# Attention scores from two float32r parts, two heads side by side in the rows of the array, in place of three bf16 parts

### What does this kernel compute?

```python
q = (x @ wq.T).reshape(B, T, H, D).transpose(0, 2, 1, 3)   # H = 16, D = 16
k = (x @ wk.T).reshape(B, T, H, D).transpose(0, 2, 1, 3)
v = (x @ wv.T).reshape(B, T, H, D).transpose(0, 2, 1, 3)
q, k, v = (_l2norm(q), _l2norm(k), _l2norm(v))
scores = jnp.einsum('bhqd,bhkd->bhqk', q, k) * tau[0]
scores = jnp.where(causal, scores, -jnp.inf)
p = jax.nn.softmax(scores, axis=-1)
out = jnp.einsum('bhqk,bhkd->bhqd', p, v)
```

### Which lines change?

q and k are split into two float32r parts, whose three products fill 48 columns of a slot of 64. Two heads lie side by side in 128 columns, so one turn carries both: each turn has four matmuls against a float32r identity in place of eight bf16 transposes, and its copy moves 512 float32 columns. The scores of even heads contract over partitions 0 to 63, those of odd heads over 64 to 127. The two masks of a diagonal pair come after both score matmuls. The number of turns stays 16.

```diff
-    Q_PARTS, K_PARTS = (0, 0, 0, 1, 1, 2), (0, 1, 2, 0, 1, 0)
+    Q_PARTS, K_PARTS = (0, 1, 0), (0, 0, 1)
+    SLOT = P // 2
...
-            q_slots, k_slots = (first_sb(name, [P, TILES * GH, P]) for name in ("q_slots", "k_slots"))
-            qT, kT = ([first_sb(name, [P, GH, T])] for name in ("qT0", "kT0"))
+            q_slots, k_slots = (first_sb(name, [P, TILES * GH, SLOT]) for name in ("q_slots", "k_slots"))
+            qT, kT = ([first_sb(name, [P, GH // 2, T])] for name in ("qT0", "kT0"))
...
+        two_heads = lambda slots, i, hp: slots[:, i * GH + 2 * hp:i * GH + 2 * hp + 2, :].rearrange("p x w -> p (x w)")
+        head_rows = lambda rows, a, h: rows[a][SLOT * (h % 2):SLOT * (h % 2) + SLOT, h // 2, :]
...
-                for part in range(3):
+                for part in range(2):
...
-                    if n in (6, 8, 10):
+                    if n in (6, 8):
                         part = (n - 6) // 2
...
                 def take_turn(g, a, n, bank):
                     dve.wait_ge(s_tr, g * TURNS + n + 1)
-                    dst = (qT, kT)[n // 2 % 2][a]
-                    dve.tensor_copy(dst[:, n // 4, (n % 2) * 1024:(n % 2 + 1) * 1024], banks[:, bank, :].bitcast(BF16)).then_inc(s_trev, 1)
+                    dst = (qT, kT)[n // 4 % 2][a]
+                    dve.tensor_copy(dst[:, n // 8, n % 4 * CHUNK:(n % 4 + 1) * CHUNK], banks[:, bank, :]).then_inc(s_trev, 1)
...
+                dve.tensor_copy(ident_r[:], ident[:])
                 dve.tensor_copy(ident_bf[:], ident[:]).then_inc(s_const, 1)
...
-                    buf = (q_slots, k_slots)[n // 2 % 2]
-                    for j in range(8):
-                        ins = pe.transpose(banks[:, bank, :].bitcast(BF16)[:, j * P:(j + 1) * P], buf[:, (n % 2 * 8 + j) * GH + n // 4, :], ident_bf[:])
+                    buf = (q_slots, k_slots)[n // 4 % 2]
+                    for j in range(CT):
+                        ins = pe.matmul(banks[:, bank, j * P:(j + 1) * P], two_heads(buf, n % 4 * CT + j, n // 8), ident_r[:], start=True, stop=True)
                     ins.then_inc(s_tr, 1)
...
                         for h in range(2):
-                            ins = pe.matmul(banks[:, 2 * (w % 2) + h, off:], kT[a][:, 2 * hp + h, kt * P:(kt + 1) * P],
-                                            qT[a][:, 2 * hp + h, qc * CHUNK + off:(qc + 1) * CHUNK], start=True, stop=kt < qc * CT)
+                            ins = pe.matmul(banks[:, 2 * (w % 2) + h, off:], head_rows(kT, a, 2 * hp + h)[:, kt * P:(kt + 1) * P],
+                                            head_rows(qT, a, 2 * hp + h)[:, qc * CHUNK + off:(qc + 1) * CHUNK], start=True, stop=kt < qc * CT)
+                        for h in range(2):
                             if kt >= qc * CT:
                                 ins = pe.matmul(banks[:, 2 * (w % 2) + h, off:off + P], ident_bf[:], later[:, 0, :], start=False, stop=True)
                         ins.then_inc(s_qk, 1)
```

More of the change, by code:

```diff
@@ L932, in first_sb @@
             def first_sb(name, shape):
-                return first.enter_context(nc.sbuf_tensor(name, shape, BF16))
-            q_slots, k_slots = (first_sb(name, [P, TILES * GH, P]) for name in ("q_slots", "k_slots"))
-            qT, kT = ([first_sb(name, [P, GH, T])] for name in ("qT0", "kT0"))
+                return first.enter_context(nc.sbuf_tensor(name, shape, F32R))
+            q_slots, k_slots = (first_sb(name, [P, TILES * GH, SLOT]) for name in ("q_slots", "k_slots"))
+            qT, kT = ([first_sb(name, [P, GH // 2, T])] for name in ("qT0", "kT0"))
         gu_raw, gu_hi, gu_lo = ([sb(f"{name}0", [P, DK, 2 * WIDTH], dt)[:]] for name, dt in (("gu_raw", F32), ("gu_hi", F32R), ("gu_lo", F32R)))
@@ L964, in attention_and_experts @@
         ident_bf = own_sb("ident_bf", [P, P], BF16)
+        ident_r = own_sb("ident_r", [P, P], F32R)
         ss = own_sb("ss", [P, 3 * TILES * GH])
@@ L968, in attention_and_experts @@
         v_pad = own_sb("v_pad", [P, 2, TILES, GH, 32])
-        qT.append(own_sb("qT1", [P, GH, T], BF16))
-        kT.append(own_sb("kT1", [P, GH, T], BF16))
+        qT.append(own_sb("qT1", [P, GH // 2, T], F32R))
+        kT.append(own_sb("kT1", [P, GH // 2, T], F32R))
         probs = own_sb("probs", [P, RING, GH, CHUNK])
@@ L1196, in _ @@
                 pool.memset(v_pad[:], 0.0).then_inc(s_half, 1)
-                pool.memset(k_slots[:, :, SPARE:], 0.0).then_inc(s_half, 1)
+                pool.memset(k_slots[:, :, SPARE:].bitcast(F32), 0.0).then_inc(s_half, 1)
                 pool.memset(later_f[:], 0.0).then_inc(s_half, 1)
-                pool.memset(q_slots[:, :, SPARE:], 0.0).then_inc(s_pads, 1)
+                pool.memset(q_slots[:, :, SPARE:].bitcast(F32), 0.0).then_inc(s_pads, 1)
                 pool.wait_ge(s_half, 4)
                 pool.memset(v_pad[:, :, :, :, HD:HD + 1], 1.0).then_inc(s_pads, 1)
-                pool.memset(k_slots[:, :, SPARE:SPARE + 3], 1.0).then_inc(s_pads, 1)
+                pool.memset(k_slots[:, :, SPARE:SPARE + 3].bitcast(F32), 1.0).then_inc(s_pads, 1)
                 for n in range(2):
@@ L1297, in stage @@
                         dve.tensor_tensor(v_pad[:, a].rearrange("p i h c -> p (i h) c")[:, :, 0:HD], rows_of(2), per_head(inv_of(2)), ALU.mult).then_inc(s_unit, 1)
-                    if n in (6, 8, 10):
+                    if n in (6, 8):
                         part = (n - 6) // 2
-                        dve.wait_ge(s_left, g * 2 + part) if part else dve.wait_ge(s_unit, (g + 1) * 3)
+                        dve.wait_ge(s_left, g + 1) if part else dve.wait_ge(s_unit, (g + 1) * 3)
                         for w, (buf, parts) in enumerate(((q_slots, Q_PARTS), (k_slots, K_PARTS))):
@@ L1304, in stage @@
                                     dve.tensor_copy(buf[:, :, at * HD:(at + 1) * HD], rows_of(w)).then_inc(s_slots, 1)
-                    if n in (7, 9):
-                        part = (n - 7) // 2
+                    if n == 7:
+                        part = 0
                         dve.wait_ge(s_slots, g * SLOT_WRITES + sum(x <= part for x in Q_PARTS + K_PARTS))
@@ L1309, in stage @@
                             at = parts.index(part)
-                            ins = dve.tensor_tensor(rows_of(w), rows_of(w), buf[:, :, at * HD:(at + 1) * HD], ALU.subtract)
+                            ins = dve.tensor_tensor(rows_of(w), rows_of(w), buf[:, :, at * HD:(at + 1) * HD].bitcast(F32), ALU.subtract)
                         ins.then_inc(s_left, 1)
@@ L1332, in row_maxima @@
                             dve.wait_ge(s_bneg, g * 3 + part + 1)
-                            dve.tensor_tensor(neg_max[:], neg_max[:], q_slots[:, :, SPARE + part], ALU.subtract).then_inc(s_bm, 1)
+                            dve.tensor_tensor(neg_max[:], neg_max[:], q_slots[:, :, SPARE + part].bitcast(F32), ALU.subtract).then_inc(s_bm, 1)
                     for n in range(2 * GH):
                         dve.wait_ge(s_btr, g * 2 * GH + n + 1)
-                        dve.tensor_copy(qT[a][:, n // 2, (n % 2) * 1024:(n % 2 + 1) * 1024], banks[:, n % 4, :].bitcast(BF16)).then_inc(s_bqT, 1)
-                    dve.memset(q_slots[:, :, SPARE:SPARE + 3], 0.0)
+                        dve.tensor_copy(qT[a][:, n // 4, n % 4 * CHUNK:(n % 4 + 1) * CHUNK], banks[:, n % 4, :]).then_inc(s_bqT, 1)
+                    dve.memset(q_slots[:, :, SPARE:SPARE + 3].bitcast(F32), 0.0)
+                dve.tensor_copy(ident_r[:], ident[:])
                 dve.tensor_copy(ident_bf[:], ident[:]).then_inc(s_const, 1)
@@ L1388, in _ @@
                 first_units()
-                for part in range(3):
+                for part in range(2):
                     first_slots(part)
-                    if part < 2:
-                        stage(0, 0, 7 + 2 * part)
+                    if part == 0:
+                        stage(0, 0, 7)
                 for n in range(TURNS):
@@ L1472, in rows_again @@
                         width = min((i + 1) * P - kc * CHUNK, CHUNK)
-                        ins = pe.matmul(banks[:, n % 4, 0:width], qT[a][:, h, i * P:(i + 1) * P], kT[a][:, h, kc * CHUNK:kc * CHUNK + width], start=True, stop=kc < i // CT)
+                        ins = pe.matmul(banks[:, n % 4, 0:width], head_rows(qT, a, h)[:, i * P:(i + 1) * P], head_rows(kT, a, h)[:, kc * CHUNK:kc * CHUNK + width], start=True, stop=kc < i // CT)
                         if kc == i // CT:
@@ L1480, in rows_again @@
                             pe.wait_ge(s_bqT, g * 2 * GH + n - 3)
-                        for j in range(8):
-                            ins = pe.transpose(banks[:, n % 4, :].bitcast(BF16)[:, j * P:(j + 1) * P], q_slots[:, ((n % 2) * 8 + j) * GH + n // 2, :], ident_bf[:])
+                        for j in range(CT):
+                            ins = pe.matmul(banks[:, n % 4, j * P:(j + 1) * P], two_heads(q_slots, n % 4 * CT + j, n // 4), ident_r[:], start=True, stop=True)
                         ins.then_inc(s_btr, 1)
```

### What did one profiled run look like?

How to read it: one execution, slowest core, us unless ns; L and a number is a source line. 1 busy time by engine, 2 the same in 40 slices (tenths; PEclk the granted TensorE clock), 3 DMA queues, 4 the chain that set the end, 5 groups by cost and what they waited for, 6 DMA issues and landing times. The chain is left out here.

```text
span 1674.7 us, 21084 instructions
## 1 busy us (share of the span) xinstructions
PE 1358.6 (81%) x7104; PEld 797.8 (48%) x7148; DVE 1039.4 (62%) x1565; ACT 827.3 (49%) x1146; POOL 610.3 (36%) x478
## 2 busy tenths in 40 slices
PE   4267686887787888774888997888887999999996
PEld 2022142343234434454434344332266888888886
DVE  3387995998699998137362643726466555455446
ACT  3567657756774662212485774866532222222221
POOL 3287787578667765020000000001122333233233
PEclk8676588898889898887999998999898999999998
DMA  5142442333143331000000000000042222222111
GB/s 169 48 153 95 161 140 82 124 131 122 69 141 123 130 124 67 0 21 0 2 1 2 2 2 3 1 28 5 3 116 70 78 88 92 86 78 75 56 63 57
DMA packets 67475, 117.63 MB, mean 70 GB/s; under 512 B 7712, under 2 KB 17184, under 8 KB 67360
## 3 DMA queue, kind: packets, MB, share of 16 engines
q1 hardware_dynamic: 67360, 116.19, 20.9%
HBM read 109.61 MB, written 6.55 MB: 69 GB/s over the span
## 5 line engine op out<-in xcount | busy, mean ns | idle before, releaser
L1251 ACT ACTIVATE probs<-banks 128x1024 f32<-128x1024 f32 (+3 forms) x320 | 269.1, 894 | 146.2 <-PE banks L1497 79.7
L551 DVE TENSOR_TENSOR_SCAN h<-decay,h_last,banks 128x512 f32<-128x512 f32 x256 | 324.9, 1270 | 0.9 <-ACT decay L312 0.9
L223 POOL TENSOR_TENSOR h<-h,c_rep 128x1024 f32<-128x1024 f32 x128 | 302.2, 2361 | 53.1 <-DVE h L551 45.1
L709 PE MATMUL banks<-du,pick 128*128 128x512 f32 x256 | 162.4, 662 | 94.7 <-DVE h L551 71.0
L1648 POOL TENSOR_TENSOR e_h_lo<-e_hid,e_h_hi 128x512 fp32r<-128x512 f32 x96 | 124.9, 1301 | 311.3 <-ACT e_h_hi L1675 311.3
L312 ACT ACTIVATE decay<-decay,a_rep 128x512 f32<-128x512 f32 x256 | 176.8, 717 | 98.5 <-DMA decay<-step_sizes 97.6
L541 DVE TENSOR_TENSOR banks<-banks,b_rep 128x512 f32<-128x512 f32 x256 | 174.0, 680 | 74.6 <-PE banks L709 73.9
L1668 ACT ACTIVATE e_silu<-banks 128x512 f32<-128x512 f32 x96 | 57.4, 598 | 310.4 <-PE banks L1819 310.4
L1710 DVE TENSOR_TENSOR e_gu<-e_silu,banks 128x512 f32<-128x512 f32 x96 | 66.0, 688 | 184.1 <-PE banks L1819 183.3
L1494 PE MATMUL banks<-qT,kT 128*128 128x512 bf16 (+3 forms) x596 | 158.3, 360 | 18.1 <-ACT probs L1251 12.9
L1507 PE MATMUL banks<-probs,v_pad 128*32 128x512 f32 (+3 forms) x1280 | 152.3, 550 | 0.0
(11 more groups left out here) (252 smaller groups left out, 2661.7 us busy)
## 6 DMA issues: line engine op xcount, KB each, us to landing
decay<-step_sizes SPq DMA_DIRECT2D x256, 256.0 KB
e_c_ring<-routing_weights SPq DMA_DIRECT2D x64, 192.0 KB, 2.9
e_c_ring<-routing_weights SPq DMA_DIRECT2D x64, 128.0 KB, 2.9
step_sizes<-v SPq DMA_DIRECT2D x4, 1024.0 KB, 4.9
e_c_ring<-routing_weights SPq DMA_DIRECT2D x64, 64.0 KB, 2.5
gu_raw<-in_gu_wT_dram SPq DMA_DIRECT2D x4, 768.0 KB, 4.8
e_gu_raw<-in_gu_wT_dram SPq DMA_DIRECT2D x4, 768.0 KB, 4.7
x_tok<-in_x_dram SPq DMA_DIRECT2D x4, 512.0 KB, 7.8
```

The lines of the kernel that those rows point to most:

```text
L223: pool.tensor_tensor(h[:, Q % HELD, j:j + 2, :], h[:, Q % HELD, j:j + 2, :], c_rep[:, c % 2:c % 2 + 1, :].broadcast_to([P, 2, CHUNK]), ALU ...
L551: dve.tensor_tensor_scan(h[:, Q % HELD, j, :], decay[:, K % DECAYS, :], banks[:, U + K % 4, :], h_last[:, column(K)], ALU.mult, ALU.add).t ...
L709: pe.matmul(banks[:, U + K % 4, :], pick[:, j % 2, i, :], du[:, s, j // 2, :], start=True, stop=True).then_inc(s_uf, 1)
L1251: act.activation(probs[:, u % RING, 2 * hp:2 * hp + 2, off:], banks[:, 2 * (w % 2):2 * (w % 2) + 2, off:], ACT.Exp).then_inc(s_exp, 1)
```

### How long did it take before?

| what | value |
|---|---|
| median of three runs | 1672.27 us |
| the profiled execution: its time, its span | 1676.48 us, 1674.7 us |
| TensorE (PE) busy | 1358.6 us, 81% |
| VectorE (DVE) busy | 1039.4 us, 62% |
| ScalarE (ACT) busy | 827.3 us, 49% |
| exponentials (L1251): first and last start | 803.4 us, 1221.6 us |
| exponentials: busy, idle time before them | 269.1 us, 146.2 us (released by PE) |
| score matmuls (L1494): busy; mean weight load | 158.3 us; 99 ns |
| weighted sums (L1507): busy | 152.3 us |
| granted TensorE clock over the span | 0.894 |

### Did it help?

Run time went up by 1.4%.

The changed kernel takes 1692.8 us (median of 4 runs, 1691.91 to 1707.51) against 1671.15 us before; the ratio is 1.0137, with a 95% interval from 1.0099 to 1.0175. The forecast was 1632 us, with 1617 to 1659 us as the range.

The account below looks back on a forecast made before the run. TensorE was taken to bound most of the attention loop; 19 us (turn units), 11 us (projection units), 9 us (other 88) and 4.5 us (ahead of the loop) made 43 us, counted as 40: 1632 us, range 1617 to 1659 us.

Parts of the forecast that it names:

- ScalarE waits for TensorE in the loop: Attention loop: ScalarE is not the bound; its exponentials wait 146.2 us for TensorE.
- Two heads overlap in the two halves of the array's rows: Loop's score products: number unchanged, but neighbours use different row halves; the gain is there only if two heads overlap.
- The overlap was to shrink a unit's four scores by 0.45 us: Loop units: overlap shrinks scores by some 0.45 us; a turn unit falls from 2.41 to about 2.0 us.
- the float32r spacing of 0.23 us: A float32r product of 512 columns follows the last after 0.23 us, about as bf16, so type alone brings nothing.
- the 30 us that the forecast had for units with transposes (19 us) and with a projection (11 us): Loop: 0.4 us in each of 48 turn units, 19 us; 0.45 us in each of 24 projection units, 11 us.
- Half the transposes, so half their time: Loop's turn units: the change leaves a turn's transposes at half the number; eight took 0.61 us before.
- The third part ahead of the loop was to give 4.5 us: Ahead of the loop the third part goes, so TensorE's wait until 786.58 ends earlier: 4.5 us.
- The way to a slower kernel, no overlap and bare weight loads, near 1690 us: Loop: halves do not overlap, bare float32r loads cost 0.1 us in 320 pairs; slower by over 0.5%, chance 0.05.

### Why was the prediction wrong?

The forecast was 1632 us; the changed kernel took 1692.8 us against 1671.15 us.

**The main cause, which the forecast left out, is the masks.** The forecast put the cost of having masks of 128 rows among score products of 64 rows at nothing, without a reason. In 64 of the 160 units (a unit is a block of 512 queries and a tile of 128 keys) a pair of score products over 64 rows is followed by its two mask products over 128 rows, and these again by products of 64 rows. At such a change of rows TensorE waits: in a unit of 256 columns the first mask starts 0.32 us behind the pair, and the next pair 0.22 us behind the first mask, so that a masked pair takes 0.54 us, where it took 0.34 us when all products had 128 rows. With the masks contracted over 64 rows, and no other line touched, a masked pair takes 0.27 us and the kernel took 1672.1 us: 20.7 of the 21.7 us lost. Of the 0.27 us saved in a pair, some 0.2 us is the wait, and some 0.06 us comes from the two masks, which then run side by side. Without masks at all the changed kernel took 1672.8 us, 20.0 us less, and the kernel before 1666.4 us, 5 us less than with them. With each mask put between the two products of a pair, which doubles the changes of rows in a masked unit but also parts the two products, the kernel took 1752.0 us. The Trainium skill, in "TensorEngine Tiling (Array Packing)", Key Properties, says that changing the tiling mode, as opposed to the tile, drains the TensorE. The trace agrees: behind a pair of 256 columns the mask of 128 rows comes after 0.32 us, the mask of 64 rows after 0.23 us. Every unit also changes rows at the start and the end of its scores; no run priced these two changes.

**ScalarE waits for TensorE in the loop.** Right: the exponentials' idle time grew from 146.2 to 170.1 us as TensorE's work grew, with their own work unchanged.

**Two heads overlap in the two halves of the array's rows.** Right, and measured: a pair lasts as long as one product (0.38 us at 256 columns). With the two heads of a pair taken from the same half the kernel took 1723.8 us, 31 us more, although products of the two pairs still ran side by side in 45 of the 96 units without masks. The Trainium skill, "TensorE: Matmul & The Clock Gate", section "Why this matters for your kernels", has small products in distinct row groups run concurrently; the trace agrees, with the 0.38 us for one product and for two.

**The overlap was to shrink a unit's four scores by 0.45 us.** Mis-sized: it was 0.21 us (0.88 to 0.67). The forecast took the float32r spacing of 0.23 us from a steady stream of 128-row products, but a unit has two pairs and no stream: the second pair starts 0.34 us behind the first, and what follows the scores 0.33 us behind the second. It is not the 64 rows that make the first spacing long. In the kernel with extra products where TensorE idled, float32r products of 128 rows behind a break started 0.32 us after the first and then every 0.23 us, each with a weight load of 0.19 us. So the 30 us that the forecast had for units with transposes (19 us) and with a projection (11 us) came only in part: measured from one unit's weighted sums to the next one's, the 72 units of the first three groups without masks, at full clock, gave 8.2 us all together in the kernel with 64-row masks.

**Half the transposes, so half their time.** Wrong: four float32r transposes of 128 columns take 0.59 us, eight bf16 ones took 0.54. Each is about twice as long, so nothing was saved in the 48 units that carry them. At 1.2 GHz it is the same: a bank of eight bf16 or of four float32r transposes takes 0.85 us.

**The third part ahead of the loop was to give 4.5 us.** Right for the wait, which is 5.0 us shorter (17.4 us in place of 22.4), but most of it was lost right behind it, and to the clock. In the kernel before, the clock rose to 2.4 GHz in the seventh of the 16 banks of transposes, 5.7 us after their start, and the 16 took 10.0 us. In the changed kernel it stayed at 1.2 GHz throughout, and they took 13.9 us, with TensorE at work without a break. All seven kernels with float32r transposes show these 13.9 us at 1.2 GHz, both with bf16 transposes the 10.0 us. From the first transpose to the first weighted sum it is 25.5 us in place of 21.1.

**The way to a slower kernel, no overlap and bare weight loads, near 1690 us.** Its time was nearly met, by another mechanism: the overlap took place, and with a part of it taken away the kernel took 1723.8 us. The near hit is luck and says nothing for the reason given.

**The clock was not in the forecast.** TensorE was at 1.2 GHz for 83 us of the loop in place of 31. That is not where the 21.7 us went: with 64-row masks it stayed at 77 us and the kernel was as fast as the one before. But it probably took what the unmasked units gained. In the kernel with 64-row masks, the units that meet 1.2 GHz were together 10.4 us longer than in the kernel before, the changes between groups 2.3 us longer and all others 9.8 us shorter; and in the last of the four groups of heads the clock cost the changed kernel at least 3.9 us, since an extra product in most units made that group so much shorter (115.2 to 111.3 us). With extra products where TensorE idled the time at 1.2 GHz was halved to 42 us and the kernel took 1693.4 us, but those products cost time themselves, so that run does not price the clock. One of the places is known: in each of the first three groups of the changed kernel the clock fell right behind an idle time of 1.9 us; in the kernel before it stayed up behind 1.7 to 1.8 us at the same place, and it stayed up when six extra products filled the gap. Why it falls oftener elsewhere was not settled.

### What carries over to other kernels?

When products are packed into halves of the array's rows, look at every product between them, the small ones too: a mask of 128 columns had the next product 0.06 us behind it in a stream of 128-row products, and each change to a neighbour of 64 rows then cost some 0.1 us more. Bring the neighbours to the same rows, or gather them so that rows change seldom. Take the spacing of a product from a burst of the same length, as a steady stream shows less than the first two products of a burst (0.23 against 0.32 us). And half the instructions, in a type whose short products take twice as long, is no saving.

### What did the runs show of the hardware that was not expected?

- The wait at a change of rows does not depend on whether one or two products stand ahead of it: the mask came 0.32 us behind a pair and behind a single product of 256 columns.
- A change of type alone brings no such wait: in the kernel with 64-row masks, bf16 masks follow float32r pairs of 256 columns and the same rows after 0.23 us, and float32r pairs follow the masks after 0.04 us. Without masks the next float32r pair follows after 0.22 us.
- A float32r product of 128 columns takes about twice a bf16 one (4 in 0.59 us against 8 in 0.54 us), while at 512 columns and 128 rows the spacings in a stream are alike (0.23 and 0.22 us).
- Float32r transposes kept TensorE at work for 13.9 us ahead of the loop and the clock stayed at 1.2 GHz; with bf16 transposes in their place it rose after 5.7 us.
- Two score products in the same half of the rows did not run side by side, but a later pair in the other half ran beside them when it had nothing to wait for (four products in 0.67 us).
- Extra products in idle stretches raised the granted clock (1.2 GHz for 42 us in place of 83) without making the loop shorter.
